# Attention with a bias network on eight cores: the lead's vectors turned by TensorE, its first layer as K=2 products

## The chip, the cores and the metric

The kernel runs on the 8 cores of one Trainium2 chip. Each core takes one of the 8 sequences; nothing is exchanged between them. The time is that of the slowest core, in microseconds (us). The engines of a core work through queues of their own, in order, and wait for each other on semaphores: TensorE (PE; its weight loads are PEld), VectorE (DVE), ScalarE (ACT), GpSimd (POOL) and SyncE (SP), which only issues loads and stores (DMA).

## The reference, cut to what matters

x is 8 x 512 x 512; 16 heads of 64; one key and value head shared by all. `null_kv` is `cond_64`.

```python
def rel_pos_bias(n, w0, b0, g0, w1, b1, g1, w2, b2, dtype):
    pos = jnp.arange(-n + 1, n, dtype=dtype)[:, None]
    h = jax.nn.silu(ln(pos @ w0 + b0, g0))        # first layer
    h = jax.nn.silu(ln(h @ w1 + b1, g1))          # hidden layer
    h = h @ w2 + b2
    ...
xn = ln(x, g_norm)
q = (xn @ Wq) ...; k, v = split(xn @ Wkv); null key and value in front of k, v
q = l2norm(q) * q_scale; k = l2norm(k) * k_scale
sim = q k^T * 8 + bias (null_attn_bias for the null key), causal
out = softmax(sim) v
return x + ln(out @ Wout, g_out)
```

Only distances 0 to 511 are wanted of the bias. For one input `pos` the norm of the first layer is a line in the distance d: with c0, c1 the centred w0 and b0 and g0 the gain, feature f at distance d is (c0 f d + c1 f) g0 f r(d), where r(d) is the root of the variance, a square in d.

## The kernel before, in words

Products in full precision are made of fp32r halves: a tensor is split in a high half (ScalarE, the copy rounds) and a low half (the rest, a subtraction on VectorE or GpSimd), and three products hi hi, hi lo, lo hi are summed in PSUM. The work has three parts.

*The lead.* The bias network stands on all 512 distances: features on the partitions, `z` (the buffer `pts`) [128, 4, 512]. `line_net` makes the four feature blocks' lines with ScalarE (Identity with a scale and a bias per partition, of `dist_row`), GpSimd the roots (`net_rstd`), `turn_roots` spreads them along the free axis in PSUM, `scale_net` multiplies (VectorE), `hi_hidden` and `silu_net` take Silu twice, rounded (`hh_hi`, shown as `ot_hi`) and full; `lo_hidden` subtracts. `hidden_product` (8 products for each block k: W1's high and low halves, shown as `wo_hi`, `wo_lo`) and `hidden_low` (4 for each k) sum the hidden layer in four banks. Behind it `sum_hidden` adds b1, `stats`, `mean` and `centre` norm it (roots on GpSimd), `silu` and `turn_hidden`, `drain_hidden` turn it, `table_product` and `finish_table` make the table of biases `tab`, which goes through HBM (`bias_rows`) and comes back shifted as `tb`, one load for each pair of heads. Beside this x is normalised (`stats_x`, `shift_x`, `normalise_x`), turned (`turn_x`) and split (`hi_x`, `lo_x`), Wq is split (`hi_wq`, `lo_wq`; Wq's raw copy lies in `qa`), and `null_key_weights` (GpSimd) with `null_weights` (VectorE) fold the null key into extra columns of Wkv.

*The projections.* `project_q:n` (12 products of 512 columns, for half the heads and one tile of 128 rows), norms (`square_q`, `sum_q`, `root_q`, `scale_q`), halves (`hi_q`, `lo_q`), `turn_q`; `keys_values`. Six to seven of the eight projections stand ahead of the first scores.

*The pair loop*, 8 pairs of heads: `scores`, `add_bias` (with the running minimum), `exponent`, `turn`, `drain`, `pv`, `scale_out`, and pieces of the output product `out` in gaps; then the output norm and the residual. x is loaded a second time for the residual, in pair 4.

The order of the work on every engine is one list written out in the source, `SCHEDULE`: each engine takes from it the steps that are its own, in that order; `@vector` and the like say who makes a low half. SyncE's order is its own code. Small vectors are loaded as columns, an element each, or broadcast over 128 partitions:

```python
sp.dma_start(net_col[:, i, :], src.rearrange("(k p) -> p k", p=P), ...)   # w0, b0, g0
sp.dma_start(dst, src.partition_broadcast(P)).then_inc(cols_in, 16)        # null key, scales
```

Of the kernel before, what the change touches and what calls it, by code (L numbers as in the profile page):

```python
# [19 lines left out]
CH = 2  # L20
# [38 lines left out]
    mean_net:0 fill:0 line_net:0 line_net:1 line_net:2 hi_w1:0 hi_w1:1 sums_net:0 small_constants:0 centre_net:0 moments_by_part:0  # L59
    stats_x:0 stats_x:1 split_net:0 moments_net:0 root_net:0 mean_x:0 guard_net:0 stats_x:2 mean_x:1 stats_x:3 mean_x:2 mean_x:3  # L60
    warm_up:0 rest_net:0 turn_roots:0 scale_net:0 scale_net:1 lo_w1:0@vector hi_hidden:0 lo_hidden:0 null_key:0 scale_net:2 root_x:0
    silu_net:0 warm_up:1 hidden_product:0 hidden_product:1 lo_w1:1@vector hi_hidden:1 line_net:3 hi_wq:0 silu_net:1 hi_hidden:2
    hi_wq:1 root_null_key:0 scale_null_key:0 hi_wq:2 normalise_x:0 normalise_x:1 hi_hidden:3 lo_wq:0@vector shift_x:0 scale_net:3
    hidden_low:0 hidden_low:1 hidden_product:2 lo_wq:1@vector turn_x:0 turn_x:1 hidden_low:2 hidden_low:3 normalise_x:2
    normalise_x:3 hi_wq:3 null_weights:0 lo_hidden:1 null_weights:1 hidden_low:4 hidden_low:5 turn_x:2 hidden_low:6 hidden_low:7
    hi_x:0 silu_net:2 lo_x:0 lo_x:1 place_mask:0 null_key_weights:0 null_key_weights:1 null_key_weights:2 lo_wq:2@vector turn_x:3
# [1556 lines left out]
```

## Time and profile before

| | |
|---|---|
| time, median of 3 runs | 182.72 us (180.26 to 183.44) |
| the profiled execution | 183.05 us |
| its span, slowest core | 181.5 us (cores 175.3 to 181.5) |
| busy, of the span | PE 154.8 us (85%), DVE 121.6 (67%), ACT 108.8 (60%), POOL 83.4 (46%) |
| longest chain | PE 54%, DVE 13%, ACT 11%, DMA 7% |

The span is from the first to the last instruction of a core; the execution has 1.55 us more around it. Busy time says how long an engine ran, not whether anybody waited for it; the chain of waits follows back from the last instruction to what released each step. A row of the timeline has the start, the duration in us, engine, line of the source, operation and tiles, and in brackets the idle time before it and what ended it.

### The profile page before, as it was taken

How to read it: one execution, taken by the hardware profiler on the slowest of the kernel's cores; microseconds unless marked ns; L12 is line 12 of the kernel's file. 1: busy time of each engine (PE TensorE's matmuls, PEld its weight loads, DVE VectorE, ACT ScalarE, POOL GpSimd, SP SyncE). 2: the span in 40 equal slices, each digit the busy share in tenths (PEclk: the TensorE clock that was granted, in tenths of full speed). 3: DMA queues.
4: the chain of work that ended last, by engine and by line, in shares of the span. 5: the costliest groups of instructions: out<-in, count | busy, mean ns of one | idle time of the engine just before them, and what ended most of it. 6: DMA issues, size and time to landing. Idle time of an engine off the chain costs nothing.

```text
span 181.5 us, 3092 instructions; the slowest of 8 cores (175.3 to 181.5 us)
## 1 busy us (share of the span) xinstructions
PE 154.8 (85%) x924; PEld 109.4 (60%) x924; DVE 121.6 (67%) x314; ACT 108.8 (60%) x255; POOL 83.4 (46%) x150
## 2 busy tenths in 40 slices
PE   0639663968999999979999999996999999999980
PEld 0537450835889877727747455764576675768850
DVE  1476589999789665487497877791764973411694
ACT  3427177714145829789699899995778876341000
POOL 7331197006898968541491395631223260502131
PEclk9999978696999999996999999999999999999996
DMA  1986942062000002510906440399022000000023
GB/s 1 233 233 178 346 139 62 4 150 81 0 0 0 0 11 39 196 29 5 252 8 125 139 144 0 65 237 226 0 76 72 0 0 5 2 2 0 4 106 125
DMA packets 11459, 14.95 MB, mean 82 GB/s; under 512 B 4273, under 2 KB 5106, under 8 KB 11442
## 3 DMA queue, kind: packets, MB, share of 16 engines
q1 hardware_dynamic: 11442, 14.74, 29.7%
q8 instruction: 8, 0.13, 0.3%
q14 instruction: 9, 0.07, 0.1%
HBM read 12.73 MB, written 1.09 MB: 76 GB/s over the span
## 4 chain that ended last, share of the span: by engine, by line
PE 54%; DVE 13%; ACT 11%; DMA 7%; issue 7%; SPq 4%; POOL 1%; DVEq 0%; POOLq 0%; ACTq 0%
PE ps_g L673 11%; DMA qa<-L_cond_Wq 7%; PE ps_o L754 7%; PE ps_pt L729 7%; ACT pr L975 6%; PE ps_g L769 6%; PE ps_s L719 4%; PE ps_s L720 3%; DVE wq_lo L453 3%; PE ps_s L769 3%; PE ps_s L673 2%; PE ps_o L673 2%; PE ps_pt L739 2%; PE ps_g L643 1%; PE ps_s L643 1%
## 5 line engine op out<-in xcount | busy, mean ns | idle before, releaser
L1443 DVE CUSTOM_DVE_ANT_0 pr<-ps_s,tb,nsn 128x512 f32<-128x512 f32 (+1 forms) x64 | 32.8, 544 | 13.5 <-PE ps_s L720 9.2
L975 ACT ACTIVATE pr<-pr,mn 128x512 f32<-128x512 f32 (+1 forms) x64 | 35.2, 552 | 2.9 <-DVE mn L1443 2.3
L729 PE MATMUL ps_pt<-ident,pr 128*128 128x128 f32 x160 | 23.2, 278 | 0.3 <-ACT pr L975 0.2
L729 PEld LDWEIGHTS ps_pt<-ident,pr 128*128 128x128 f32 x160 | 18.4, 142 | 5.5 <-issue 1.9
L754 PE MATMUL ps_o<-pts,v 128*64 128x512 f32 (+3 forms) x128 | 21.2, 446 | 0.3
L719 PE MATMUL ps_s<-ka,qa 128*128 128x512 f16 (+1 forms) x64 | 19.1, 306 | 2.6 <-issue 1.4
L1458 DVE COPY pts<-ps_pt 128x512 f32<-128x512 f32 x20 | 13.6, 688 | 7.4 <-PE ps_o L754 4.4
L720 PE MATMUL ps_s<-kb,qb 65*128 65x512 f16 (+1 forms) x64 | 18.4, 304 | 0.0
L988 ACT ACTIVATE pts<-ps_pt 128x512 f32<-128x512 f32 x20 | 11.8, 594 | 8.5 <-PE ps_pt L729 6.9
L1103 POOL TENSOR_TENSOR rq<-qssg,half 128x8 f32<-128x8 f32 x8 | 14.1, 1765 | 5.5 <-DVE qssg L1377 5.5
L465 POOL TENSOR_TENSOR wo_lo<-xs,wo_hi 128x1024 fp32r<-128x1024 f32 x4 | 9.5, 2378 | 11.8 <-ACT wo_hi L900 11.8
L754 PEld LDWEIGHTS ps_o<-pts,v 128*64 128x64 f32 x128 | 7.8, 135 | 10.4 <-issue 10.3
L719 PEld LDWEIGHTS ps_s<-ka,qa 128*128 128x128 f16 x64 | 6.3, 99 | 10.5 <-DVE mn L1443 4.6
L975 ACT ACTIVATION_READ_ACCUMULATOR pr<-pr,mn 128x1 f32 x64 | 12.1, 189 | 0.0
L1155 POOL TENSOR_TENSOR dn<-nsn,mn 128x4 f32<-128x4 f32 x16 | 3.5, 221 | 17.2 <-DVE mn L1443 15.2
L673 PE MATMUL ps_g<-wq_hi,xt_hi 128*128 128x512 f32 x24 | 11.0, 458 | 0.3 <-issue 0.2
L1466 DVE TENSOR_TENSOR of<-ps_o,rb 128x512 f32<-128x512 f32 x8 | 5.5, 688 | 7.3 <-issue 7.3
L673 PE MATMUL ps_g<-wq_lo,xt_hi 128*128 128x512 f32 x24 | 10.2, 426 | 0.0
L1169 POOL COPY rrw<-rr 128x256 f32<-128x256 f32 x16 | 6.3, 397 | 8.4 <-DVE rr L1451 8.4
L673 PE MATMUL ps_g<-wq_hi,xt_lo 128*128 128x512 f32 x24 | 10.0, 415 | 0.0
L1162 POOL TENSOR_TENSOR den<-rs,pn 128x4 f32<-128x4 f32 x16 | 3.6, 227 | 13.4 <-ACT pn L981 9.0
L470 POOL TENSOR_TENSOR xt_lo<-of,xt_hi 128x512 fp32r<-128x512 f32 x4 | 5.1, 1282 | 8.8 <-ACT xt_hi L1002 8.8
(258 smaller groups left out, 393.1 us busy)
## 6 DMA issues: line engine op xcount, KB each, us to landing
tb<-bias_rows SPq DMA_DIRECT2D x8, 512.0 KB, 4.8
xs<-x SPq DMA_DIRECT2D x8, 256.0 KB, 5.7
qa<-L_cond_Wq SPq DMA_DIRECT2D x4, 512.0 KB, 14.5
xs<-L_cond_Wout SPq DMA_DIRECT2D x4, 512.0 KB, 5.5
pr<-L_cond_w SPq DMA_DIRECT2D x2, 512.0 KB, 8.9
qb<-qa SPq DMA_DIRECT2D x7, 128.0 KB, 2.3
out<-xs SPq DMA_DIRECT2D x3, 256.0 KB, 2.1
tb<-L_cond_b SPq DMA_DIRECT2D x1, 256.0 KB, 7.3
```

The costliest lines, as they stand in the source:

```text
L465: eng.tensor_tensor(wo_lo[:, w, :], wo_in(k), wo_hi[:, w, :].bitcast(F32), ALU.subtract).then_inc(wo_ready, 1)
L673: mm = pe.matmul(bank[:], xt[:, k, r], w[:, k, cols], start=k == 0 and xt is xt_hi and w is wq_hi, stop=k == KC - 1 and xt is xt_lo)
L719: pe.matmul(o, qa[:, 2 * p + h, r], ka[:, N - S_N[t]:], start=True, stop=False)
L720: pe.matmul(o, qb[p % 2][:, h, r], kb[0:DH + 1, N - S_N[t]:], start=False, stop=True).then_inc(qk_ps, 1)
L729: mm = pe.transpose(ps_pt[n % 2][:, col + (t - b) * P:col + (t - b + 1) * P], pr[:, slot(p, h), S_AT[t] + (t - b) * P:S_AT[t] + (t - b + 1 ...
L754: mm = pe.matmul(ps_o[h * DH:(h + 1) * DH, b * P:N], v[:, b, :], pts[:, (GROUPS * p + g) % PSLOTS, col:col + (T - b) * P], start=b == 0, s ...
L769: pe.matmul(end_banks[t][:], o(q)[:, r], w[:, q, :], start=q == 0 and w is wo_hi and o is ot_hi, stop=False)
L975: act.activation(e, e, ACT.Exp, bias=mn[:, s, t:t + 1], scale=-1.0, accum_out=rs[:, s, t:t + 1]).then_inc(exp_done, 1)
L988: act.activation(pts[:, n % PSLOTS, :], ps_pt[m % 2][:], ACT.Copy).then_inc(pt_drained[m % 2], 1)
L1103: pool.tensor_tensor(dst, src, half[:, 0:width], ALU.pow).then_inc(ready, 1)
L1443: dve.tensor_tensor_reduce(pr[:, s, S_AT[t]:S_AT[t] + S_N[t]], ps_s[i % SBANKS][:, 0:S_N[t]], tb[p % 2][:, h, 0:S_N[t]], 1.0, nsn[:, t, 2 ...
L1458: dve.tensor_copy(pts[:, n % PSLOTS, :], ps_pt[m % 2][:]).then_inc(pt_drained[m % 2], 1)
```

## The change

It rewrites the lead and writes `SCHEDULE` anew, through to its end.

- Vectors w0, b0, g0, g_norm, g1, b2 and the null value are loaded by ScalarE's queue as rows of 128 into one tile `vec` (12 loads with the scales, null key, null bias and b1), turned by TensorE (`turn_vectors`) and drained (`drain_vectors`).
- The scale product and the null key are made on one partition (`null_key`), and cast over 128 partitions by a K=1 product (`cast_null`, `drain_cast`).
- The lines' coefficients are turned to two rows (`turn_lines`, `drain_lines`), the points (d r(d), r(d)) too (`turn_points`, `drain_points`), and `draw_line` makes each feature block as one K=2 product in PSUM; Silu reads PSUM. `line_net`, `turn_roots` and `scale_net` are gone.
- b1 is split in two rows and added in PSUM by K=2 products (`add_b1`), ahead of the hidden products; `sum_hidden` is gone. `centre` takes the root with it, the hidden layer is turned before the Silu, and `silu` takes gain g1 as its scale: `drain_hidden` is gone.
- `normalise_x` goes from ScalarE to VectorE, `shift_x` is gone; the null value is placed by ScalarE.
- Wq is loaded, split and multiplied by the null key in two column blocks (heads 0 to 7, heads 8 to 15), the first ahead of W1.
- All `hidden_product` and `hidden_low` stand ahead of `project_q:0`, and the null values behind the first scores.
- x for the residual is loaded one tile a pair, from pair 4 on, behind the bias.

```diff
@@ sync engine
-            for i, src in enumerate((w0[0, :], b0, g0)):
-                sp.dma_start(net_col[:, i, :], src.rearrange("(k p) -> p k", p=P),
-                             allow_slow_non_contiguous=True).then_inc(net_in if i < 2 else gain_in, 16)
             for t in range(T):
                 sp.dma_start(xs[:, t, :], x[0, t * P:(t + 1) * P, :]).then_inc(x_in[t], 16)
+            load_wq(0, 0)
+            load_wq(0, 1)
...
-                if p == 4:
-
-                    sp.wait_ge(wo_ready, KC)
-                    sp.wait_ge(nvw_ps, 2)
-                    for t in range(T):
-                        sp.dma_start(xs[:, t, :], x[0, t * P:(t + 1) * P, :]).then_inc(res_in[t], 16)
+                if p >= 4:
+
+                    t = p - 4
+                    if t == 0:
+                        sp.wait_ge(wo_ready, KC)
+                        sp.wait_ge(nvw_ps, 2)
+                    sp.dma_start(xs[:, t, :], x[0, t * P:(t + 1) * P, :]).then_inc(res_in[t], 16)
@@ tensor engine
+            def turn_vectors(n):
...
+                elif n == 1:
+                    pe.wait_ge(cols_in, 16 * 2)
+                    o = Q + 2 * KC
+                    pe.transpose(net_banks[3][:, P:P + 2 * KC], vec[Q:o, :], ident[Q:o, Q:o]).then_inc(vec_ps, 1)
...
+            def turn_points():
+
+                bank = claim("uv", 0)
+                pe.wait_ge(points_made, 1)
+                for m in range(T):
+                    mm = pe.transpose(bank[0:2, m * P:(m + 1) * P], net_uv[:, m, :], ident[:])
+                mm.then_inc(lines_ps, 1)
+
+            def draw_line(k):
+
+                bank = claim("ln", k)
+                pe.wait_ge(lines_out, 2)
+                pe.matmul(bank[:], lines[:, k * P:(k + 1) * P], points, start=True, stop=True).then_inc(line_ps, 1)
+
+            def add_b1(m):
...
+                pe.matmul(net_banks[m][:], ones_r[:], b1_parts[:], start=True, stop=False)
@@ scalar engine
-            def line_net(k):
...
-                act.activation(z[:, k, :], dist_row, ACT.Identity, scale=net_a[:, 0, k:k + 1], bias=net_a[:, 1, k:k + 1]).then_inc(line_made, 1)
+            def hi_hidden(k):
+
+                bank, _ = bank_of("ln", k)
+                act.wait_ge(line_ps, k + 1)
+                act.activation(hh_hi[:, k, :], bank[:], ACT.Silu).then_inc(hh_hi_made, 1)
...
+            def silu(k):
+
+                act.wait_ge(h_turned, k + 1)
+                act.wait_ge(vec_out, 2)
+                act.activation(ht[:, k, :], net_banks[k][:], ACT.Silu, scale=g1_col[:, k:k + 1]).then_inc(h_drained, 1)
@@ vector engine
-            def sum_hidden(m):
...
-                dve.tensor_tensor(z[:, m, :], net_banks[m][:], row_b1, ALU.add).then_inc(z_sum, 1)
...
+                dve.wait_ge(z_rstd, m + 1)
+                dve.tensor_scalar(z[:, m, :], net_banks[m][:], zmv[:, m, 0:1], zrstd[:, m:m + 1], ALU.subtract, ALU.mult).then_inc(z_centred, 1)
...
-            def shift_x():
+            def normalise_x(t):
 
                 dve.wait_ge(mv_ready, T)
                 dve.wait_ge(rstd_ready, 1)
-                dve.scalar_tensor_tensor(shift[:], mv[:, :, 0], -1.0, rstd[:], ALU.mult, ALU.mult).then_inc(shift_made, 1)
+                dve.tensor_scalar(xs[:, t, :], xs[:, t, :], mv[:, t, 0:1], rstd[:, t:t + 1], ALU.subtract, ALU.mult).then_inc(xn_ready, 1)
```

How the order moves, in three places. First VectorE at the start, before, from the net's sums (`net_sum`) on:

```order
L1245 TENSOR_REDUCE net_sum<-net_col 128x2
L1502 CAST ident<-ident 128x128
L1503 CAST flip<-flip 128x128
L1506 TENSOR_REDUCE low_pn<-ident 128x1
L1506 TENSOR_REDUCE low_nv<-ident 128x1
L1509 TENSOR_SCALAR sign_pn<-low_pn 128x1
L1509 TENSOR_SCALAR sign_nv<-low_nv 128x1
L1250 TENSOR_TENSOR net_c<-net_col,ps_s 128x8
```

VectorE at the start in the change:

```order
L1614 MEMSET vec 2x128
L1429 BN_STATS bn<-xs 128x6 x2
L1323 COPY net_col<-ps_pt 128x12
L1434 BN_AGGR mv<-bn 128x2
L1355 TENSOR_REDUCE net_sum<-net_col 128x2
L1429 BN_STATS bn<-xs 128x6
L1360 TENSOR_TENSOR net_c<-net_col,ps_s 128x8
```

Two statistics of x now stand ahead of the net's first step, and the constants are made later, between the points and their drain.

TensorE in the change, from the turning of the vectors to the first hidden products (`vec` is the tile of vectors, `net_a` the lines, `net_uv` the points, `tb` the two drained, `ot_lo` and `wo_hi` hidden low half and W1):

```order
L641 MATMUL ps_s<-net_pair,avg 128x2
L590 MATMUL ps_pt<-ident,vec 128x8
L606 MATMUL ps_s<-ident,net_a 2x128 x4
L646 MATMUL ps_pt<-net_rest_sum,avg 128x1
L651 MATMUL ps_pt<-ident,avg 128x128 x4
L614 MATMUL ps_g<-ident,net_uv 2x128 x4
L621 MATMUL ps_g<-tb 128x512
L621 MATMUL ps_s<-tb 128x512
L600 MATMUL ps_s<-cast_row,ones 128x144
L621 MATMUL ps_o<-tb 128x512
```

Before, TensorE had here:

```order
L577 MATMUL ps_s<-net_pair,avg 128x2
L598 MATMUL ps_pt<-tb,avg 128x128 x4
L582 MATMUL ps_pt<-net_rest_sum,avg 128x1
L590 MATMUL ps_g<-ident,net_rstd 128x128 x4
L598 MATMUL ps_pt<-tb,avg 128x128 x4
L608 MATMUL ps_s<-wo_hi,ot_hi 128x512 x2
```

The turning of the gains (L590 of the change) stands between the moments and the lines' turning, and the lines are products.

SyncE in the pair loop, before:

```order
L521 DMA tb<-bias_rows 128x2x512
L544 DMA xs<-x 128x512 x4
L534 DMA qb<-qa 64x1024
L521 DMA tb<-bias_rows 128x2x512
L534 DMA qb<-qa 64x1024
```

and in the change:

```order
L533 DMA tb<-bias_rows 128x2x512
L557 DMA xs<-x 128x512
L546 DMA qb<-qa 64x1024
L533 DMA tb<-bias_rows 128x2x512
L557 DMA xs<-x 128x512
```

Of the four tiles of x one is left ahead of the next pair's q and bias.

## Rows read from the trace of the kernel before

**Rows 1.** Cores: span and mean granted TensorE clock.

```profile
core 0: 181.5 us, clock 0.953
```

**Rows 2.** Stretches of core 0: length, busy us by engine, clock, DMA share, GB/s.

```profile
24.20:42.90 18.70, 13.42 (x45) 8.83 (x45) 17.77 (x20) 11.03 (x16) 6.85 (x4) 0.78 0.32 88
42.90:78.00 35.10, 34.98 (x232) 27.51 (x232) 25.14 (x53) 19.36 (x33) 28.42 (x33) 0.97 0.13 35
...
120.00:125.00 5.00, 3.47 (x24) 1.58 (x23) 2.22 (x9) 3.82 (x14) 1.55 (x5) 1.00 1.03 281
```

**Rows 3.** The chain of waits, 40 to 80 us: start, us, what.

```profile
42.94 3.97 PE ps_g L673 x12
46.91 2.81 PE ps_s L673 x12
...
72.88 0.63 PE ps_g L651 x2
...
77.06 1.04 PE ps_g L698 x8
```

**Rows 4.** Timeline, the start: start, us, engine, what.

```profile
4.03 0.16 DVE L1245 TENSOR_REDUCE net_sum<-net_col 128x2 f32<-128x8 f32 x1 [4.03 <-DMA net_col<-L_cond_b]
...
7.93 1.36 DVE L1334 BATCH_NORM_STATS2 bn<-xs 128x6 f32<-128x512 f32 x2 [2.48 <-DMA xs<-x]
...
11.41 1.02 POOL L1103 TENSOR_TENSOR net_rstd<-net_ve,half 128x4 f32<-128x4 f32 x1 [5.12 <-DVE net_ve L1286]
...
12.58 1.08 PE L590 MATMUL ps_g<-ident,net_rstd 128*128 128x128 f32 x4 [1.67 <-POOL net_rstd L1103]
...
15.77 1.22 PE L608 MATMUL ps_s<-wo_hi,ot_hi 128*128 128x512 f32 x2 [0.40 <-ACT ot_hi L848]
```

**Rows 5.** Loads: issuer, count, KB each, median us from issue to landing.

```profile
xs<-x SPq DMA_DIRECT2D x8, 256.0 KB, 5.7
...
ks_row<-L_cond_k_scale SPq DMA_DIRECT2D x1, 32.0 KB, 12.3
...
net_col<-L_cond_b SPq DMA_DIRECT2D x1, 2.0 KB, 2.8
...
g_col<-L_cond_g_norm SPq DMA_DIRECT2D x1, 2.0 KB, 8.9
```

**Rows 6.** Timeline, VectorE and GpSimd, 22 to 53 us.

```profile
22.70 2.36 POOL L1131 TENSOR_TENSOR of<-qa,nk_row 128x1024 f32<-128x1024 f32 x1 [1.40 <-DVE nk_row L1228]
...
23.18 2.96 DVE L453 TENSOR_TENSOR wq_lo<-qa,wq_hi 128x1024 fp32r<-128x1024 f32 x1 [0.56 <-ACT wq_hi L889]
...
25.02 3.34 POOL L1131 TENSOR_TENSOR rb<-qa,nk_row 128x1024 f32<-128x1024 f32 x1
...
26.07 2.32 DVE L1345 SCALAR_TENSOR_TENSOR shift<-mv,rstd 128x4 f32<-128x4 f32 x1
...
34.53 0.73 DVE L1351 SCALAR_TENSOR_TENSOR xt_lo<-ps_g,g_col,xt_hi 128x512 fp32r<-128x512 f32 x1
...
36.39 0.42 DVE L1419 TENSOR_SCALAR kb<-mask_u 1x512 f16<-1x512 uint8 x1 [0.22 <-DVE xt_lo L1351]
...
36.84 1.22 DVE L453 TENSOR_TENSOR wq_lo<-qa,wq_hi 128x1024 fp32r<-128x1024 f32 x1
...
47.19 0.20 POOL L1107 TENSOR_TENSOR zve<-zmv,eps 128x1 f32<-128x1 f32 x1
47.47 0.55 POOL L1103 TENSOR_TENSOR zrstd<-zve,half 128x1 f32<-128x1 f32 x1
...
52.38 0.67 DVE L1377 TENSOR_SCALAR qssg<-qss 128x8 f32<-128x8 f32 x1
```

**Rows 7.** Timeline, SyncE and VectorE, 115 to 127 us.

```profile
115.42 2.60 SPq L544 DMA_DIRECT2D xs<-x  x4
...
118.63 0.59 SPq L521 DMA_DIRECT2D tb<-bias_rows  x1
...
126.01 0.75 DVE L1443 CUSTOM_DVE_ANT_0 pr<-ps_s,tb,nsn 128x512 f32<-128x512 f32 x1 [3.61 <-DMA tb<-bias_rows]
```

More of the change, by code:

```diff
@@ L115 @@
-    scores:60 lo_out:5@gpsimd spread:12 spread:13 drain:39@vector drain:40@scalar add_bias:58 add_bias:59 add_bias:60 add_bias:61
-    add_bias:62 add_bias:63 null_distance:14 scores:61 scores:62 turn:41 drain:41 exponent:61 pv:18 pv:19 pv:20 scores:63
-    scale_out:6 out:5 out:16 turn:42 turn:43 null_distance:15 denominator:14 lo_out:6@gpsimd hi_out:6 exponent:62 exponent:63
-    null_exponent:15 out:11 turn:44 drain:42@vector drain:43@vector drain:44@vector drain:45@scalar invert:14 invert:15
@@ new lines @@
+    null_distance:6 spread:4 spread:5 lo_wo:3@gpsimd null_distance:7 turn:15 turn:16 pv:6 exponent:25 exponent:26 exponent:27
+    hi_nvw:0 null_exponent:6 drain:16@vector exponent:28 drain:17 invert:5 add_bias:28 add_bias:29 add_bias:30 add_bias:31
+    drain:18@vector scores:29 scores:30 pv:7 turn:17 turn:18 scores:31 pv:8 exponent:29 null_exponent:7 exponent:30 exponent:31
+    exponent:32 hi_out:2 drain:19@scalar scores:32 out:0 scores:33 scores:34 turn:19 out:1 turn:20 scores:35 scores:36 scale_out:2
@@ new lines @@
+    denominator:10 spread:10 denominator:11 out:8 scores:44 scores:45 pv:12 pv:13 pv:14 scores:46 turn:29 turn:30 scores:47
+    scores:48 out:9 out:10 scale_out:4 hi_out:3 hi_out:4 null_exponent:11 drain:32@vector turn:31 turn:32 scores:49 turn:33 turn:34
+    spread:11 exponent:48 drain:33@scalar drain:34@scalar exponent:49 exponent:50 exponent:51 exponent:52 exponent:53 scores:50
+    scores:51 pv:15 scores:52 scores:53 scores:54 pv:16 pv:17 add_bias:48 add_bias:49 add_bias:50 add_bias:51 invert:10 add_bias:52
@@ new lines @@
+    lo_out:3@vector lo_out:4@gpsimd null_distance:12 lo_out:5@gpsimd invert:11 add_bias:53 add_bias:54 add_bias:55 scale_out:5
+    add_bias:56 denominator:12 null_distance:13 null_distance:14 spread:12 denominator:13 denominator:14 turn:35 scores:55 scores:56
+    turn:36 drain:35 drain:36@scalar drain:37@vector add_bias:57 invert:12 hi_out:5 exponent:54 exponent:55 out:2 out:3 scores:57
+    turn:37 scores:58 turn:38 add_bias:58 exponent:56 null_exponent:12 drain:38@scalar null_exponent:13 exponent:57 out:4 turn:39
@@ new lines @@
+    turn:40 scores:59 scores:60 add_bias:59 add_bias:60 invert:13 add_bias:61 add_bias:62 drain:39@scalar null_exponent:14
+    exponent:58 drain:40@vector add_bias:63 exponent:59 drain:41 exponent:60 spread:13 pv:18 scores:61 scores:62 scores:63 pv:19
+    turn:41 turn:42 pv:20 out:5 out:16 turn:43 exponent:61 exponent:62 null_exponent:15 exponent:63 drain:42@scalar drain:43@scalar
+    drain:44@scalar hi_out:6 out:11 turn:44 turn:45 null_distance:15 denominator:15 spread:14 spread:15 drain:45@scalar
@@ L323, in build @@
         wq_hi_made = sem("wq_hi_made")
[L324 removed]
+        wq_ready = sem("wq_ready")
         prod_made = sem("prod_made")
```

505 lines of the change are left out of this document (282 added, 223 removed).

## The prediction

> **What bounds the kernel now.** I read the views in this order. The view of the cores first: the profiled core is the longest, 181.5 us [rows 1]. Then busy time by stretch [rows 2]: from 42.9 us TensorE is busy for 34.98 of 35.10 us, and it stays close to full until 169 us, but from 24.2 to 42.9 us it has 13.42 of 18.70 us at a mean clock of 0.78, while VectorE has 17.77. So the lead, up to the first query projection at 42.94 us, is bound by VectorE and what feeds it, and everything behind it by TensorE. The chain of waits says the same: from 42.94 us it is one TensorE piece after another up to the null-value product at 77.06 us, ahead of the first scores [rows 3]. What the lead saves therefore comes out at the end, if TensorE is not left waiting behind it. One more hole matters, at 120 to 125 us: TensorE is busy for 3.47 of 5 us [rows 2].
>
> **The start.** Before, VectorE has the net's vectors at 4.03 us, idles 2.48 us for x, and GpSimd takes the root at 11.41 us: a chain of 7.4 us, 4.9 without the idle time [rows 4]. In the change two statistics of x stand ahead of the draining of the turned vectors on VectorE. x took 5.7 us to land [rows 5] and is now issued first, at 0.73 us, so 6.4 us; two statistics take 1.36 [rows 4]: 7.8 us. The same chain (4.9) and the four small operations of the null key (0.3) put the root at 13.0, and 1.02 more at 14.0. The points are turned in 1.08 us as the roots were [rows 4], but VectorE has one statistic, ten constants and the drain in between (0.7 + 1.4 + 0.7): 16.8 us. A K=2 product of 512 columns is not in the trace; the nearest is a full-precision product of 256 columns, 0.63 us for its two passes [rows 3], so between 0.6 and 1.7, and I take 0.9, near the row at full clock plus half of it. The first line stands at 17.7 us; the first hidden product of before ran at 15.77 [rows 4]. The start is 2 us worse, and Identity lines and their scaling, four each, are gone for it.
>
> **The lead's middle.** Here VectorE and GpSimd take turns. A VectorE subtraction of two SBUF tensors takes 1.22 us alone (36.84 us) but 2.96 beside GpSimd's first product, ending 1.1 us after it; the 128x4 shift took 2.32, until GpSimd's second product had ended; and a 128x8 tensor_scalar took 0.67 [rows 6]. In the change GpSimd makes the low half of W1 (2.4 us, as its 128x1024 product [rows 6]) from 18.3 us, behind the roots of x; the split of b1 on VectorE waits for it, and ends at 21.4. From there up to the last operand of the first projection VectorE has 4 normalisations at 0.42 (the tensor_scalar of 512 at 36.39 us [rows 6]; upper bound 0.8), 4 hidden low halves at 0.7 and 4 low halves of x at 0.75 (0.73 at 34.53 us [rows 6]), 4 null-weight sums and 3 low halves of Wq at half of 1.2, and two drains (0.4): 1.7 + 2.8 + 3.0 + 2.4 + 1.8 + 0.4 = 12.1 us. GpSimd has 5 null products at 1.2 and the other half of W1, 8.4 us. The sums and the operations on PSUM, 5.4 us, ran beside GpSimd unharmed before, the other 6.7 wait their turn: of GpSimd's 8.4 I charge 5.5 (bounds 3 and 8.4). VectorE is through at 39.0 us.
>
> The Trainium skill says the same of the lock and goes further (SBUF — State Buffer, Who interferes with whom): a tensor_scalar in a two-port mode waits for any GpSimd instruction, one that only writes too. By it moving the normalisation from ScalarE to VectorE has a price of its own, beside the filling with constants, which the change puts there; no row before settles this for 512 columns. It would add at most 1 us to the sum.
>
> TensorE in the same stretch: 52 products of 512 columns at 0.234 (2.81 us for 12 [rows 3]) for the hidden layer and b1, and 16 turns of x. Until 28 us it waits for operands; then 44 products and 8 turns are left, 10.3 + 1.0: 39.4 us. The two engines arrive together, and the first projection ends at 42.3 us, against 46.91 before [rows 3]: **-4.6 us.**
>
> **Behind it.** Before, 30.15 us lie between that end and the null-value product at 77.06, all busy. The change makes one product less behind it, turns 16 tiles in a row and covers its table products under the Silus, 1.5 us less work: 28.6. But all hidden products now stand ahead of the projections, so only the second projection covers the normalisation (until 45.1 us). VectorE needs 4 statistics and 4 aggregates (3.5 us), GpSimd four times 0.20 + 0.55 [rows 6] and one null product, then a last subtraction: 46.7 us. TensorE idles 1.6 there, 1.3 while the last Silu finishes, and 0.7 (an estimate, from the same taking of turns) for a late low half of q: 3.6. 32.2 instead of 30.15: **+2.0 us.**
>
> **Clock.** The first projection of before took 3.97 us instead of 2.81: its first products ran at the lower level, 1.2 GHz, after TensorE had waited in the microseconds before [rows 2, 3]. In the change it waits twice, before the hidden products and behind the second projection. None to two such spells fall on the path; I charge one: **+1.2 us.**
>
> **The pair loop.** In pair 4 SyncE issues all of x (four loads, 115.42 us) ahead of q and the bias of pair 5, so that bias was issued at 118.63 and VectorE waited 3.61 us for it, until 126.01 [rows 7]; TensorE lost 1.5 us [rows 2]. The change issues one tile of x per pair, behind the bias. The wait goes: **-1.5 us.** The null-value product is moved behind the first scores: it is work either way, so 0. Low halves of Wout move to VectorE and the copies of the null value to ScalarE, at 56 us and 30 us; TensorE covers both, and if VectorE falls behind there, each costs up to 1.2 us. The rest of the loop is written in another order with the same instructions: 0, with 1.5 us to either side.
>
> **The sum:** -4.6 + 2.0 + 1.2 - 1.5 = -2.9. The profiled execution took 183.05 us (span 181.5, 1.55 around it), so 180.15, 0.984 of it; on the median of 182.72 that is **179.8 us.** Three runs of before lie between 180.26 and 183.44, so 2% is about what a measurement can tell from no change; the border is 179.1.
>
> **Rivals.**
> *TensorE keeps its clock and the wait behind the second projection is short.* For it: roots of 0.55 leave GpSimd room, and its null product could fall behind them. No spell (-1.2) and half of the idle time (-1.8): 176.8, with the same lead.
> *The turns cost their full price.* VectorE waits out all 8.4 us of GpSimd, as it did for the shift (+2.9, less what TensorE was late anyway, 0.5): the lead's gain is gone and only the reload is left, 182.2. The change does then not do what it says, it trades one VectorE queue for another.
> *The small vectors land late.* The gains of x and g1 are ScalarE's eighth and ninth loads, issued near 4.7 us if each costs 0.5; needed at about 10.4. On SyncE's queue such loads took 8.9 and 12.3 us behind the big ones [rows 5]. Then they land at 13.6 to 17.0. Their turning stands on TensorE ahead of the turning of the lines and of the rest product, on which the root depends: 3.2 to 6.6 us later for everything, 183.0 to 186.4. It decides from about 6 us of landing, and costs more than 2% at the upper row. Against it: with little queued ahead, such loads took 2.8 us [rows 5], and ScalarE's loads do not stand in SyncE's queue.
>
> The Trainium skill (DMA: Bandwidth & Descriptors, Queues, rings and completion order) has each DMA engine go round between the queues packet by packet, SP's and ACT's being separate; by it the vectors land early and this rival falls to nothing. No run before loads from ScalarE.
>
> **Chances.** My sum 0.42 (with 1.6 us around it, a third of it beyond the 2% border); full clock 0.27; full price of the turns 0.18; late vectors or a pair loop that came out worse 0.13. So faster by over 2% 0.14 + 0.27 = 0.41, within 2% 0.28 + 0.18 = 0.46, slower 0.13. The range reaches from 1.5 us under the fast rival, 175.3, to between the last two, 184.3.
>
> **What the new profile would show.** Right: net sum near 8 us, first line near 17.7, first projection's end at 42.3, a TensorE gap of 1.6 us behind the second projection, null-value product or first scores near 75.5 to 76, no wait for the bias at pair 5. Wrong, if the second vector turn waits past 10.5 us; if normalisations take over 1 us each; or if TensorE has holes between 50 and 75 us, where VectorE has the low halves of Wout and of Wq's second block on top of what it had.

## The result and the profile after

The changed kernel takes 183.30 us (median of 20 runs, 181.98 to 184.43), the kernel before 182.59 (20 runs beside it). The ratio is **1.0098, 95% interval 1.0068 to 1.0127**: 1.8 us slower. Here and below a ratio compares fast executions alone, those in which no die was slowed and which lie within 1.5% of the kernel's fastest. The forecast was 179.8 us, 0.984. Of its four terms two came out near their size, the one behind the lead (by two errors that cancel, see below) and the pair loop; the clock's +1.2 did not come, and the lead, forecast to gain 4.6 us, lost 2.3.

The view of the cores, as [rows 1], of the changed kernel. The time of a run is that of the longest core, here 7. The traced execution took 184.43 us, the longest of the 20, so its late core is a little worse than usual:

```profile
core 0: 178.9 us, clock 0.993
...
core 3: 177.9 us, clock 0.970
...
core 7: 182.6 us, clock 0.993
```

The timeline of its start on core 7, which answers to [rows 4] (start and duration in us, engine, line, operation; in brackets the idle time before it and what ended it):

```profile
3.14 0.36 ACTq L1087 DMA_DIRECT2D cast_row<-L_cond_null_attn_bias  x1
3.91 0.54 ACTq L1089 DMA_DIRECT2D vec<-L_cond_g  x1
...
5.60 0.16 DVE L1355 TENSOR_REDUCE net_sum<-net_col 128x2 f32<-128x8 f32 x1
...
12.59 0.21 DVE L1303 SCALAR_TENSOR_TENSOR cast_row<-net_row 1x64 f32<-1x64 f32 x1 [4.90 <-DMA cast_row<-L_cond_null_attn_bias]
```

```profile
13.62 0.27 PE L590 MATMUL ps_pt<-ident,vec 8*128 8x8 f32 x1 [5.29 <-DMA vec<-L_cond_g]
...
18.93 2.07 PE L621 MATMUL ps_g<-tb 2*128 2x512 f32 x2 [1.11 <-DVEq L1345]
20.80 1.91 PE L621 MATMUL ps_s<-tb 2*128 2x512 f32 x2
...
26.53 2.07 PE L651 MATMUL ps_pt<-ident,avg 128*128 128x128 f32 x8
28.53 1.22 PE L630 MATMUL ps_s<-b_parts,ones_r 2*128 2x512 f32 x2
...
35.82 1.00 PE L661 MATMUL ps_s<-wo_hi,ot_hi 128*128 128x512 f32 x2
36.65 0.62 PE L661 MATMUL ps_pt<-wo_hi,ot_hi 128*128 128x512 f32 x2
```

The net's sum is there at 5.60 us, 2 us ahead of the forecast. Then VectorE waits 4.9 us for the rows of the null key (one wait covers its four small loads), with the net's own steps queued behind, and TensorE 5.3 us for g_norm and g1, with the lines queued behind. On the eight cores this turn runs at 9.86 to 13.62 us, and on each of them the first line starts 5.3 us later, at 15.16 to 18.93 (median 17.2).

From the first line to the end of the first projection there is no bracket on TensorE: it never waits. And it is slow. A line is one full-precision product in two passes (x2), and the next starts 1.87 us later; two hidden products of 512 columns take 0.85 us up to 36 us and 0.46 behind. The windows of core 7 as [rows 2] (busy time and count of each engine, then the granted clock and the DMA's share and rate):

```profile
18.90:28.50 9.60, 9.57 (x19) 4.72 (x19) 4.71 (x8) 5.85 (x10) 8.40 (x9) 1.00 0.07 19
28.50:46.40 17.90, 17.90 (x70) 14.25 (x70) 15.27 (x17) 5.40 (x12) 9.91 (x7) 1.00 0.22 74
46.40:78.00 31.60, 29.89 (x211) 23.94 (x209) 26.58 (x54) 16.68 (x30) 22.03 (x28) 1.00 0.15 35
120.00:125.00 5.00, 5.00 (x41) 3.33 (x39) 3.70 (x14) 4.20 (x14) 1.43 (x6) 1.00 0.65 218
```

TensorE is full from 18.9 to 46.4 us, where before it had 13.42 us in 18.7 and VectorE 17.77 [rows 2]. The bound of the lead has moved from VectorE to TensorE. The granted clock reads 1.00 on this core, though its products take twice what they take behind 36 us, which is what the lower of the two levels, 1.2 GHz, costs. Core 3 tells more: its first lines take half as long as core 7's, the fourth 1.9 us, and there the column follows:

```profile
17.62 1.12 PE L621 MATMUL ps_g<-tb 2*128 2x512 f32 x2 [1.10 <-DVEq L1345]
18.59 1.02 PE L621 MATMUL ps_s<-tb 2*128 2x512 f32 x2
...
20.70 1.91 PE L621 MATMUL ps_g<-tb 2*128 2x512 f32 x2
```

```profile
17.50:20.70 3.20, 3.08 (x9) 1.46 (x10) 0.20 (x2) 1.66 (x3) 2.59 (x3) 0.95 0.50 143
20.70:25.00 4.30, 4.12 (x12) 2.35 (x11) 4.13 (x6) 4.05 (x8) 4.24 (x6) 0.50 0.01 2
25.00:30.00 5.00, 5.00 (x16) 3.75 (x17) 5.00 (x5) 0.89 (x3) 4.92 (x5) 0.50 0.00 0
```

From 17.62 us on TensorE was busy without a break when its clock fell to one half: what it had done was lines of two rows. Ahead of the first line it had idled 1.10 us, so this trace alone does not tell the lines from that hole; e3 does.

The chain of waits, as [rows 3], has the first projection in one piece at the full clock on core 7 (2.81 us, not the 3.97 of before), and the timeline the gap behind the second one:

```profile
46.52 2.81 PE ps_g L728 x12
```

```profile
53.24 1.09 PE L674 MATMUL ps_s<-ident,pts 128*128 128x128 f32 x8 [1.12 <-DVE pts L1417]
```

In pair 5 the bias is issued after one tile of x, not four, and VectorE's wait of [rows 7] is gone; TensorE is full from 120 to 125 us, where it had 3.47 of 5:

```profile
117.43 0.35 SPq L557 DMA_DIRECT2D xs<-x  x1
117.87 0.47 SPq L546 DMA_DIRECT2D qb<-qa  x1
118.39 0.56 SPq L533 DMA_DIRECT2D tb<-bias_rows  x1
119.01 0.49 SPq L557 DMA_DIRECT2D xs<-x  x1
```

### The profile page after: what moved, and what is told of

It is laid out like the page before. It is cut to its first block, busy times and chain, and to the rows that moved or that the text cites. A ratio compares the mean times of both kernels' runs of the same rounds, so it can differ in the third digit from the quotient of the medians.

```text
span 182.6 us, 3156 instructions; the slowest of 8 cores (177.9 to 182.6 us)
## 1 busy us (share of the span) xinstructions
PE 160.2 (88%) x945; PEld 111.2 (61%) x945; DVE 120.7 (66%) x320; ACT 104.2 (57%) x257; POOL 81.9 (45%) x153
## 4 chain that ended last, share of the span: by engine, by line
PE 57%; DVE 13%; issue 11%; POOL 7%; DMA 5%; ACT 2%; ACTq 1%; DVEq 0%; POOLq 0%
PE ps_o L809 8%; PE ps_pt L784 7%; PE ps_g L728 6%; PE ps_g L824 6%; DMA cast_row<-L_cond_null_attn_bias 5%; PE ps_s L824 4%; PE ps_s L774 3%; PE ps_s L775 3%; POOL rq L1184 3%; PE ps_s L661 2%; DVE qss L1471 2%; PE ps_pt L794 2%; PE ps_g L621 2%; PE ps_pt L661 2%; PE ps_s L666 2%
## 5 line engine op out<-in xcount | busy, mean ns | idle before, releaser
L774 PE MATMUL ps_s<-ka,qa 128*128 128x512 f16 (+1 forms) x64 | 18.6, 302 | 1.5 <-DVE mn L1540 1.3
L1060 ACT ACTIVATE pts<-ps_pt 128x512 f32<-128x512 f32 x25 | 14.5, 591 | 4.4 <-PE ps_pt L784 4.0
L1237 POOL TENSOR_TENSOR dn<-nsn,mn 128x4 f32<-128x4 f32 x16 | 3.2, 198 | 22.3 <-DVE mn L1540 22.3
L1555 DVE COPY pts<-ps_pt 128x512 f32<-128x512 f32 x15 | 10.2, 687 | 3.6 <-PE ps_pt L784 2.0
L809 PEld LDWEIGHTS ps_o<-pts,v 128*64 128x64 f32 x128 | 7.3, 135 | 7.6 <-issue 6.4
L728 PE MATMUL ps_g<-wq_hi,xt_hi 128*128 128x512 f32 x28 | 11.5, 411 | 0.4 <-DVE qf L1481 0.4
L728 PE MATMUL ps_g<-wq_hi,xt_lo 128*128 128x512 f32 x28 | 11.1, 396 | 0.0
L728 PE MATMUL ps_g<-wq_lo,xt_hi 128*128 128x512 f32 x28 | 11.1, 395 | 0.0
L1004 ACT ACTIVATE qsq<-ps_g 128x512 f32<-128x512 f32 x7 | 4.1, 592 | 11.0 <-PE ps_g L728 11.0
L476 POOL TENSOR_TENSOR qn<-qf,qn 128x512 f16<-128x512 f32 x6 | 7.8, 1300 | 3.5 <-ACT qn L1010 3.2
L488 POOL TENSOR_TENSOR xt_lo<-of,xt_hi 128x512 fp32r<-128x512 f32 x3 | 3.8, 1281 | 7.8 <-ACT xt_hi L1074 7.8
L775 PEld LDWEIGHTS ps_s<-kb,qb 65*128 65x128 f16 x64 | 6.3, 98 | 1.6
```

The lines of the kernel that those rows point to most:

```text
L476: eng.tensor_tensor(qn[:, n % 2, :, DH:], qf[:, n % 2, :].rearrange("p (h d) -> p h d", h=HC), qn[:, n % 2, :, 0:DH], ALU.subtract).then_i ...
L728: mm = pe.matmul(bank[:], xt[:, k, r], w[:, k, cols], start=k == 0 and xt is xt_hi and w is wq_hi, stop=k == KC - 1 and xt is xt_lo)
L774: pe.matmul(o, qa[:, 2 * p + h, r], ka[:, N - S_N[t]:], start=True, stop=False)
L775: pe.matmul(o, qb[p % 2][:, h, r], kb[0:DH + 1, N - S_N[t]:], start=False, stop=True).then_inc(qk_ps, 1)
L809: mm = pe.matmul(ps_o[h * DH:(h + 1) * DH, b * P:N], v[:, b, :], pts[:, (GROUPS * p + g) % PSLOTS, col:col + (T - b) * P], start=b == 0, s ...
L1060: act.activation(pts[:, n % PSLOTS, :], ps_pt[m % 2][:], ACT.Copy).then_inc(pt_drained[m % 2], 1)
```

## The experiments

Read from the timelines of all eight cores, medians in us: the start of the first hidden product, the end of the first projection, the first scores, and the time from there to the end. The first two columns are the ratio of times to the kernel before and its 95% interval.

| kernel | ratio | interval | first hidden | 1st projection ends | first scores | scores to end |
|---|---|---|---|---|---|---|
| before | 1 | | 15.3 | 44.3 | 76.0 | 101.7 |
| after | 1.0098 | 1.0068 to 1.0127 | 28.1 | 46.5 | 78.6 | 101.4 |
| e1 late turn | 0.9926 | 0.9885 to 0.9968 | 26.6 | 44.5 | 76.5 | 101.4 |
| e2 small vectors first | 0.9923 | 0.9885 to 0.9962 | 26.2 | 44.4 | 76.5 | 101.4 |
| e3 full rows | 0.9996 | 0.9935 to 1.0057 | 26.9 | 45.1 | 77.2 | 101.5 |
| e5 x normalised by ScalarE | 1.0077 | 1.0046 to 1.0109 | 27.8 | 46.0 | 78.0 | 101.5 |
| e6 = e1 + e3 | 0.9994 | 0.9954 to 1.0033 | 24.5 | 43.7 | 75.7 | 101.5 |
| e10 = e1 + e5 | 0.9909 | 0.9872 to 0.9945 | 25.9 | 44.5 | 76.4 | 101.5 |
| e7 = e1 + e3 + e5 | 0.9774 | 0.9719 to 0.9829 | 23.3 | 41.4 | 73.6 | 101.5 |
| e8 = e7 + loads late, fills early | 0.9827 | 0.9776 to 0.9879 | 23.5 | 42.2 | 74.2 | 101.6 |
| e9 = e7, last turns of x earlier | 0.9757 | 0.9682 to 0.9832 | 24.3 | 40.8 | 73.1 | 101.6 |
| e11 = e9 without second warm-up | 0.9765 | 0.9646 to 0.9884 | 22.3 | 40.2 | 72.6 | 101.6 |
| e12 = e9 + fills early | 0.9743 | 0.9679 to 0.9808 | 23.0 | 40.4 | 72.7 | 101.6 |
| e4 = before, reload spread | 0.9937 | 0.9883 to 0.9990 | 15.6 | 44.1 | 75.3 | 100.4 |

From the first scores on, all cores of all versions of the changed kernel agree within a few tenths of a us, save one (core 5 of e1, 103.1 us): what is won is won ahead of them. The columns are medians of cores in one execution, the ratios go by the longest core.

**The late vectors: e1 and e2.** The schedule of e1 (one wait that orders two turns on TensorE is left out here):

```diff
-    turn_vectors:0 root_null_key:0 ...
-    ... moments_net:0 turn_vectors:1 turn_lines:0 rest_net:0 warm_up:0 moments_by_part:0 null_key:0
-    ... mean_x:2 scale_null_key:0 root_net:0 guard_net:0 drain_vectors:1 drain_lines:0 make_points:0
-    turn_points:0 root_x:0 ... drain_points:0 mean_x:3
+    turn_vectors:0 ...
+    ... moments_net:0 turn_lines:0 rest_net:0 warm_up:0 moments_by_part:0
+    ... mean_x:2 root_net:0 root_null_key:0 guard_net:0 drain_lines:0 make_points:0 null_key:0
+    turn_points:0 turn_vectors:1 root_x:0 ... drain_points:0 drain_vectors:1 scale_null_key:0 mean_x:3
```

> The changed kernel with the turn of g_norm and g1 (and its drain) behind the turn of the points, and the null key's steps behind the net's root; nothing is added but one wait that orders two turns. Theory, late vectors: in the changed kernel TensorE waits 1.3 to 5.3 us (by core) for these two vectors with the lines and the rest product queued behind, and on the longest core VectorE waits 4.9 us for the null key's rows. With both moved, the first line starts at 14 to 15 us on every core instead of 15.2 to 18.9; TensorE has no hole from there to the first projection, so the first projection ends 2 to 3.5 us earlier (near 45.5 instead of 48.9 on the longest core) and the time is 0.985 to 0.995 of the kernel before, instead of 1.010. Rival, the lead's middle: the split of b1, the low halves of W1 or the low halves of the hidden layer on VectorE and GpSimd set the pace; then TensorE waits for them behind the lines, the first projection ends at most 1 us earlier, and the ratio stays at 1.005 to 1.01.

e2 leaves the order alone and holds SyncE's big loads back:

```diff
+            sp.wait_ge(null_in, 16 * 4)
+            sp.wait_ge(cols_in, 16 * 2)
             load_wq(0, 0)
```

> The changed kernel, but SyncE waits until the null key's rows and g_norm and g1 have landed before it issues Wq, W1 and Wkv. It shows what the small vectors wait for. Theory, the big loads: with only x in front of them they land at 6.5 to 8 us instead of 9.9 to 13.6, the first line stands at 14 us on all cores; W1 and the first half of Wq land some 4 us later, near 19 us, which the lines hide in part; the time is 0.99 to 1.005 of before. Rival, the cost lies in the loads themselves (8 rows of 512 B each, issued last): they still land later than 9 us, the first line stays at 15 to 19 us, and with Wq and W1 later as well the ratio is 1.02 or more.

Both give back all of the loss and a little more, 0.993 and 0.992, as both theories had it. In e1 the first line stands at 14.41 to 16.15 us on all cores, in e2 at 14.04 to 15.11. Behind it TensorE has no hole in e1 and none over 0.41 us in e2, up to the first projection, so the rest moves with it. The median core's first line comes 2.0 us earlier in e1, the latest one's 2.8; by the ratios it is 1.7% of the time, 3.1 us. The timeline of e2, core 7, tells what the vectors had waited for:

```profile
3.93 0.35 ACTq L1091 DMA_DIRECT2D vec<-L_cond_g  x1
...
7.54 0.89 SPq L503 DMA_DIRECT2D qa<-L_cond_Wq  x2
...
8.71 0.27 PE L592 MATMUL ps_pt<-ident,vec 8*128 8x8 f32 x1
```

SyncE, which waits for them, goes on at 7.54 us: they landed within 3.6 us of their issue, against some 9.7 with Wq, W1 and Wkv, 3.3 MB on SyncE's queue, beside them (issue 3.91, turn 13.62). A queue of their own did not shield them. W1, in turn, is late: its high half on ScalarE starts at 15.7 to 17.9 us in e2.

**The clock: e3.** The lines over 128 rows, 126 of them zero:

```diff
+            pool.memset(tb[1][:], 0.0).then_inc(line_zero, 1)
-                pe.matmul(bank[:], lines[:, k * P:(k + 1) * P], points, ...)
+                pe.matmul(bank[:], tb[1][:, 0, k * P:(k + 1) * P], tb[1][:, 1, :], ...)
```

> The changed kernel with its K=2 line products made over 128 rows, of which 126 are zero (GpSimd fills them early); the sums are the same. In the changed kernel a line product takes 1.9 us on most cores, but 0.97 on two of them until 20.7 us, and the hidden products behind them take 0.43 us each until 32 to 37 us and 0.23 from there, though the granted clock of the records reads 1.00. Theory, thin products: a product of two rows lets TensorE's clock fall to, or stay at, the lower level; with 128 rows it rises during or soon behind the lines, the products of b1 and the first hidden ones take half as long, and the first projection ends 3 to 5 us earlier: ratio to before 0.985 to 0.995. Rival, rows do not count (or zeros do not): lines at 1.9 us as before, ratio 1.01.

The theory held for the clock and not for the time. Core 0 starts its lines at the full clock, 1.10 us of idle time behind it, as core 3 of the changed kernel did, and keeps it through the lines and the warm-up:

```profile
15.23 1.12 PE L622 MATMUL ps_g<-tb 128*128 128x512 f32 x2 [1.10 <-DVEq L1348]
...
18.54 1.02 PE L622 MATMUL ps_g<-tb 128*128 128x512 f32 x2
...
19.64 1.16 PE L652 MATMUL ps_pt<-ident,avg 128*128 128x128 f32 x8
```

Elsewhere the clock rises by the end of the lines: on core 5 the eight warm-up passes take 1.16 us instead of 2.07, and seven of the eight cores start their hidden products at 0.28 us apiece instead of 0.51.

All traces of this document say the same. In the five kernels with lines of two rows (the changed one, e1, e2, e5, e10) 12 of the 40 cores start their lines at the full clock, and all 12 are at the lower one by the warm-up; the products of b1 behind it take 0.49 to 0.52 us apiece on all 40. In the seven with full rows (e3, e6 to e9, e11, e12) 7 of the 56 cores start at the full clock and all 7 keep it through the lines; the products of b1 take 0.26 to 0.29 us on 55 of 56. Nearly all have a hole of 1.0 to 1.6 us ahead of the first line, with either kind of line, so the hole is not what sets them apart. The 56th is core 5 of e11, which has no warm-up.

But the ratio stayed at 0.9996, and the times scatter: nine runs from 181.0 to 185.9 us and one of 199.9. The traced one took 185.94 us. Where the time went is seen best in e6.

**Both together: e6.**

> The two edits together on the changed kernel: the turn of g_norm and g1 and the null key behind the net's root, and the line products over 128 rows. Theory, the two add: first line near 15 us on all cores, lines done near 21 instead of 26.5, b1 and hidden products at 0.23 to 0.28 us; in the run with full rows alone TensorE then came to wait 0.9 us for the normalised x and 1.8 us for a low half of the hidden layer, and its clock fell for some 7 us on one core. So 1 to 2 us better than the late turn alone (0.9926): 0.982 to 0.988. Rival, the holes cost back what the clock gives: 0.99 to 1.0, with first projections between 38 and 45 us by core.

The rival came true: 0.9994, worse than the late turn alone, with first projections starting between 36.0 and 45.1 us. The median core is 0.8 us ahead of e1's (43.7 against 44.5, the end of the first projection); the longest core, which is the time, is behind. Core 1 (181.3 us) and core 7 (172.4 us) in the same execution: two rows of core 1's timeline, its windows, and core 7's windows:

```profile
28.22 0.33 PE L579 MATMUL ps_g<-ident,xs 128*128 128x128 f32 x1 [1.08 <-DVE xs L1444]
...
30.98 1.22 PE L668 MATMUL ps_s<-wo_hi,ot_lo 128*128 128x512 f32 x2 [1.77 <-DVE ot_lo L1405]
```

```profile
25.00:30.00 5.00, 3.13 (x16) 1.92 (x14) 5.00 (x4) 1.77 (x4) 5.00 (x3) 1.00 0.00 0
30.00:35.00 5.00, 4.02 (x10) 3.15 (x11) 4.71 (x6) 0.68 (x2) 3.75 (x3) 0.54 0.00 0
35.00:40.00 5.00, 5.00 (x23) 4.16 (x22) 2.96 (x6) 2.59 (x6) 0.00 (x0) 0.78 0.14 52
```

```profile
25.00:30.00 5.00, 5.00 (x28) 4.17 (x27) 4.13 (x5) 3.09 (x7) 5.00 (x4) 1.00 0.09 8
30.00:35.00 5.00, 5.00 (x23) 4.07 (x22) 4.04 (x7) 1.62 (x5) 4.17 (x3) 1.00 0.70 258
```

A faster TensorE catches up with VectorE. It waits 1.1 us for the last normalised tile of x and 1.8 for a low half of the hidden layer, where VectorE and GpSimd are both full (5.00 of 5 us with four and three operations). Behind these holes the clock falls to one half. From the first hidden product to the first projection core 1 takes 19.3 us (25.74 to 45.05), core 7, which ran into neither hole, 13.0 (23.02 to 36.02). Of the 6.3 us between them 2.9 are the holes; 0.54 and 0.78 of the clock over two windows of 5 us make another 3.4 (an estimate from these rows).

**VectorE's turns with GpSimd: e5, e10, e7.** One part of the change undone, the normalisation of x back on ScalarE:

```diff
-                dve.tensor_scalar(xs[:, t, :], xs[:, t, :], mv[:, t, 0:1], rstd[:, t:t + 1], ALU.subtract, ALU.mult)
+                dve.scalar_tensor_tensor(shift[:], mv[:, :, 0], -1.0, rstd[:], ALU.mult, ALU.mult)
+                act.activation(xs[:, t, :], xs[:, t, :], ACT.Identity, scale=rstd[:, t:t + 1], bias=shift[:, t:t + 1])
```

> The changed kernel with one part undone: x is normalised by ScalarE again (Identity with a scale and a shift, the shift one small VectorE operation), not by VectorE beside GpSimd. In the changed kernel two of these operations take 1.9 to 2.3 us on VectorE beside GpSimd's fills, two more 2.9. My prediction had the taking of turns between VectorE and GpSimd set the end of the lead; by it this version ends the first projection 2 to 3 us earlier, ratio to before 0.995. Rival, from the trace of the changed kernel: TensorE is busy without a hole from the first line to the first projection, much of it at the lower clock, so VectorE's turns are hidden: ratio 1.005 to 1.012, the same as the changed kernel.

Alone it is worth nothing that can be told from the changed kernel: 1.0077 (1.0046 to 1.0109), against 1.0098, so the rival came true. On core 7 VectorE has 11.5 busy us between 28.5 and 44.5 us and idles the rest, and TensorE is full all the same:

```profile
28.50:44.50 16.00, 16.00 (x68) 12.69 (x68) 11.52 (x15) 7.38 (x15) 8.33 (x6) 1.00 0.31 75
```

> The late turn and the normalisation on ScalarE, without the full rows: what the normalisation's engine is worth while TensorE stays at its lower clock. Theory: nothing, as in the run that moved the normalisation alone; ratio 0.988 to 0.994, that of the late turn alone (0.9926), with the first hidden product near 26.5 us. Rival: the normalisation was worth its 2% by itself once the vectors are out of the way, and the full rows nothing: ratio 0.975 to 0.982.

With the late turn it is worth nothing either, 0.9909 against 0.9926. That forecast held. With the late turn and full rows it is worth 2.2%:

> The version before, with x normalised by ScalarE. If TensorE, once its clock is up, is held by VectorE's turns with GpSimd, taking 4 to 5 us of such operations off VectorE closes the holes: no wait for x, the low halves of the hidden layer earlier, the first projection at 37 to 39 us, ratio 0.972 to 0.982. Rival, the low halves of the hidden layer still wait for GpSimd's products, or ScalarE, which now has four more operations ahead of the last Silus and high halves, is the new late one: within 0.3% of the version before.

0.9774 against 0.9994; the first projection ends at 41.4 us, not at the 37 to 39 expected, as TensorE still waits 1.3 us for the last tile on five cores, and on three of these (0, 4, 5) the clock falls behind it. The four combinations of rows and normalisation, all with the late turn, read 0.9926 (neither), 0.9994 (rows), 0.9909 (normalisation), 0.9774 (both): neither part pays without the other. The clock's worth with nothing else changed is e10 against e7: 0.9909 and 0.9774, the first projection's end 44.5 and 41.4. The reading is that TensorE at its lower clock covers VectorE's turns, and that the holes which these turns leave once TensorE is fast take the clock away again.

**Refinements: e9, e11, e12, and e8.** e7 with two items of ScalarE's order exchanged, with the second warm-up left out as well, and with GpSimd's fills moved:

```diff
-    normalise_x:0 normalise_x:1 hi_hidden:2 hi_hidden:3 normalise_x:2 hi_w1:1 normalise_x:3 hi_wq:0
+    normalise_x:0 normalise_x:1 hi_hidden:2 normalise_x:2 normalise_x:3 hi_hidden:3 hi_w1:1 hi_wq:0       (e9, e11, e12)
-WARM_UPS = (4, 4)
+WARM_UPS = (4, 0)                                                                                   (e11)
-    turn_vectors:0 ... lo_w1:0@gpsimd fill:0
+    turn_vectors:0 fill:0 ... lo_w1:0@gpsimd                                                        (e12, e8)
```

> The version with the late turn, full rows and x normalised by ScalarE, with the last two normalisations ahead of a high half of the hidden layer and the high half of W1's second part on ScalarE. In that version TensorE waits 1.3 us for the last normalised tile at 26 us, its last hole ahead of the projections, and on two cores its clock falls to the lower level behind that hole. Theory: the hole goes, the clock holds, 1 to 2 us less on the cores where it fell, ratio to before 0.968 to 0.975. Rival: the low half of the hidden layer's third block, now later, waits instead: the same ratio, 0.977.

> As the first version of this group, without the four clock-keeping products ahead of the bias products. They take 1.2 us at the full clock and 2.1 at the lower one, and nothing reads them. Theory, they only stand in the way now: 0.5 to 1 us faster than with them. Rival, they fill a stretch in which TensorE waits for the drain of the end columns and the split of b1: the same time, and where the clock has not risen by then, it rises later and the ratio is up to 0.5% worse.

> As the first version of this group, with GpSimd's constant fills (3.6 us) ahead of the net's root instead of beside the lines. This is one half of what the slower version (0.9827) added to 0.9774; the other half was the late issue of Wq and W1, whose high half then waited until 18.0 us for the load. Theory, the late loads made it slower and the fills are free: the same as the first version of this group or up to 0.3% better. Rival, the fills hold VectorE's small operations of the net by the shared access to SBUF: first line 1 us later, ratio 0.4% worse.

> The version before, and with SyncE waiting for the small vectors before it issues Wq and W1, and GpSimd's constant fills moved ahead of the net's root, where GpSimd idles 8 us. Theory: the first line comes 0.5 to 1 us earlier (14 us), GpSimd is through with the low half of W1 and its first null products 3.6 us earlier; the ratio is 0.3 to 0.8% lower than of the version before. Rival: the fills stretch the small VectorE operations of the net, or Wq and W1, 4 us later, hold the first hidden products, and it is no better or worse.

In the traced execution of e9 the hole at 26 us is gone on every core, the granted clock is 0.992 to 0.998 on all of them, and no core takes more than 175.1 us:

```profile
core 1: 174.8 us, clock 0.995
core 2: 175.1 us, clock 0.994
```

The ratio is 0.9757, just short of the 0.968 to 0.975 expected; its interval (0.9682 to 0.9832) contains e7's 0.9774, so the last step is seen in the trace (first projection's end 40.8 instead of 41.4), not in the ratio. e12 has the lowest ratio, 0.9743 (0.9679 to 0.9808; 177.01 us, 6 runs), and no core above 175.5 us in any of them: it beats both kernels. Its difference to e9 is inside the intervals, as its theory had it: no cost of the fills shows. e11 is open (0.9765, where 0.5 to 1 us less was expected; its runs scatter from 176.3 to 180.2 us, with one of 196.0, and the traced one took 180.21): seven cores start the hidden products earlier, at 20.9 to 23.0 us, but core 5 begins them at 26.49 at the lower clock and ends 3.5 us behind the next one, so the warm-up, useless to the result, may buy that the clock is up on every core. e8 did not gain what was expected: 0.9827 against 0.9774, with intervals that overlap (first projection's end 42.2 against 41.4). ScalarE's timeline on core 4 shows a likely reason: the high half of W1 waits for its load until 18.0 us, with the Silus of the lines queued behind, where in e7 it ran at 13.83:

```profile
18.00 1.06 ACT L944 ACTIVATE wo_hi<-pr 128x1024 fp32r<-128x1024 f32 x1 [10.98 <-DMA pr<-L_cond_w]
18.97 0.58 ACT L913 ACTIVATE ot_hi<-ps_g 128x512 fp32r<-128x512 f32 x1
```

In e12 the early fills cost nothing that can be told, so the late loads are left; no run has them alone with full rows. In e2 the high half of W1 was as late (17.9 us on core 2), and the first hidden product stood at 26.2 us all the same; there the slow lines are likely to have hidden it.

**The reload: e4.** The kernel before with the loop over pairs as in the change:

```diff
-                if p == 4:
-                    ...
-                    for t in range(T):
-                        sp.dma_start(xs[:, t, :], ...)
+                if p >= 4:
+                    t = p - 4
+                    ...
+                    sp.dma_start(xs[:, t, :], ...)
```

> The kernel before with one part of the change alone: the reload of x goes one tile per pair, from pair 4, each behind q and the bias of its pair, instead of four tiles ahead of the bias of pair 5. Forecast: VectorE's wait of 3.61 us for that bias goes and TensorE gets back 1.5 us, 0.992 of the time before. Rival: another wait takes its place (TensorE's sums are in step with ScalarE's exponents there) and the ratio is 0.998 to 1.002.

0.9937, 1.2 us; from the first scores to the end 100.4 us instead of 101.7. On core 0 TensorE has 5.00 of 5 us in the window that had 3.47 [rows 2]. In the changed kernel this stretch takes 101.4, as the null-value product (1.04 us [rows 3]) now lies in it.

## Why the prediction was wrong

*Start: right by luck, and a step that failed.* The first line was forecast to start at 16.8 us and starts at 17.2 on the median core, 18.93 on the longest. Two errors cancel there: the net's sum was 2 us earlier than forecast, and without late vectors the line starts at 15.2 (e1, median); the vectors, which I had landing early at no cost, held it. They were there at 9.9 to 13.6 us. This is the rival to which, together with another case, I gave 0.13, and its lower figure, 183.0 us, is near the 183.30 measured. I had argued against it from loads that took 2.8 us with little queued ahead [rows 5]; what stood beside them counted, not what stood ahead. I had also weighed the rule of the Trainium skill (DMA: Bandwidth & Descriptors, Queues, rings and completion order), by which an engine goes round between the queues packet by packet; by e1 and e2 the vectors were some 6 us later beside SyncE's loads (9.7 us from issue to use against 3.6) none the less. Held up this way they cost 3.1 us.

*The lead's middle: the step that failed most.* I had TensorE waiting for operands until 28 us and VectorE setting the end at 39.0. TensorE never waited from the first line on. It was late by its own work: a line took 1.87 us, not 0.9 (0.97 at the full clock, as core 3 and e3 show, so the size was right for the other clock), and the sum had no term for the second warm-up. Four lines, this warm-up of 2.0 us and the b1 products, 2.0 us, filled 18.9 to 30.5 us, and 48 hidden products and 16 turns were left instead of 44 and 8, the first of them at 0.51 and 0.43 us. The first projection could begin at 46.4 us on the longest core instead of 39.5. By the medians the first projection ends 2.3 us later than before, where I had it 4.6 earlier.

*The turns of VectorE and GpSimd* were dearer than the 0.42 apiece of the sum and still cost nothing in this kernel. Two normalisations took 1.93 us beside a fill of GpSimd and two more 2.91 beside its products, where 0.42 is that of one row of mask values, not of 128 rows of x [rows 6]:

```profile
24.64 1.93 DVE L1440 TENSOR_SCALAR xs<-xs,mv,rstd 128x512 f32<-128x512 f32 x2
...
27.37 2.91 DVE L1440 TENSOR_SCALAR xs<-xs,mv,rstd 128x512 f32<-128x512 f32 x2
```

```profile
24.18 2.12 POOL L1179 MEMSET qb<- 1x1024 f16 x2
26.92 1.66 POOL L1213 TENSOR_TENSOR of<-qa,cast_rows 128x512 f32<-128x512 f32 x1 [0.63 <-POOL qb L1179]
```

The Trainium skill (SBUF — State Buffer, Who interferes with whom) has a VectorE operation in a two-port mode and an instruction of GpSimd block each other for the whole of the instruction, whichever comes second waiting. The trace agrees, for a fill too: the first two normalisations, begun inside the fills (24.18 to 26.30 us), end at 26.57, right behind them. Its price came due only with the clock up, as e6 and e7 show.

*Clock: a term of +1.2 that did not come, and one left out.* I charged one spell, on the first projection or behind the second. Both ran at the full clock (2.81 us for the first). The lower clock lay where I had not looked, from the first line to 30 to 37 us. The kernel before ran its lead without lines of two rows on TensorE: its hidden products start at 15.3 us, and seven of its eight cores have them at under 0.3 us apiece by 18.5.

*Behind the lead*, forecast 32.2 us from the end of the first projection: 32.0 on core 7 (81.18 less 49.16), 31.6 to 32.0 on the others, to the first scores, which now stand where the null-value product stood. The number is right, its parts are not. Of the 3.6 us of idle time 1.7 came (1.12 behind the second projection, where I had 1.6, then 0.15 and 0.39), and the 1.5 us less of work did not come: TensorE works 30.4 us there, where it had 30.15 before. The two errors cancel.

*Pair loop*, -1.5: e4 gives -1.2 (interval 0.9883 to 0.9990, so 0.2 to 2.1 us), and -1.3 by the stretch from the scores to the end, by the mechanism forecast. Right.

So two things stood between the forecast and the time, with what they are worth one after the other: the late vectors (1.0098 to 0.9926, e1), and TensorE's clock together with VectorE's turns (0.9926 to 0.9757, e9). With both put right, in e9, the first projection ends at 40.8 us on the median core (forecast 42.3) and the ratio is 0.9757, 4.4 us below the kernel before.

## What to carry to other kernels

Ask at which clock a new stretch of TensorE work will run, and what stands ahead of it: four products of two rows cost less on paper than the VectorE work they replaced, and all that followed on TensorE ran at half speed for the next 10 to 18 us. When two engines are close, an edit that frees one is priced only together with the one that frees the other. A small load that a chain needs early is not safe on a queue of its own while megabytes move beside it; put its consumer late, or the load first, and look at what that makes late.

## What was not expected of the hardware

- Lines of 2 rows left TensorE's clock at the lower level, or it fell during them, while TensorE was busy without a break: 40 of 40 cores were at the lower level behind them (core 3: 0.50 from 20.7 us; core 7: 17.7 us of unbroken work from 18.93 before two products took 0.46 us). With the same lines over 128 rows, 126 of them zero, 55 of 56 cores were at the full one. The Trainium skill (TensorE: Matmul & The Clock Gate, What's actually happening) has the clock throttled by default and released by activity; in these runs it rises behind work, but a full busy column of the profile did not mean that it had risen.
- The granted clock reads 1.00 on cores whose products take the time of the lower level (cores 0, 4, 6 and 7 of the changed kernel, 0.43 us for a product of 512 columns against 0.23), where the lines had started at that level; it reads 0.50 on core 3, which had started them at the full one. The duration of a known product is the safer sign.
- Two holes of 1.1 and 1.8 us cost core 1 of e6 6.3 us against core 7 of the same execution: 2.9 of idle time, and the rest by the clock, which read 0.54 from 30 to 35 us and 0.78 from 35 to 40. A single hole of 1.3 us in e7 took the clock down on three cores (0, 4, 5) and left it up on two (1, 6).
